# A histogram's matmuls made smaller and spread between transposes in a fused deformable-convolution and expert kernel

## The edit

Each of the 56 kept columns gets a matmul of its own, 64x64, instead of two columns in one of 128x128. In the sampling these matmuls no longer stand in two bursts of 14 behind the turns 0 and 1 (modulo 6); they stand two behind a transpose, within the turns 0, 1 and 2: 20, 18 and 18 of them. The waits for the histogram's bank move ahead of the turn's first transpose. The last segment's 56 go two behind a matmul of four `down` calls instead of in one burst before them. `hist_acc` and `hist_sb` shrink to 64x64; DVE adds the last segment and copies the result behind `outputs(22)` instead of ahead of `outputs(20)` and `outputs(21)`.

```diff
@@ -185,8 +185,8 @@
         pk_hi = sb("pk_hi", [P, PC])
         pk_void = sb("pk_void", [P, PC])
         warm = sb("warm", [P, 2])
-        hist_acc = sb("hist_acc", [P, 2 * LO])
-        hist_sb = sb("hist_sb", [P, LO])
+        hist_acc = sb("hist_acc", [LO, LO])
+        hist_sb = sb("hist_sb", [LO, LO])
         count = sb("count", [P, NT])
 
         trow = sb("trow", [P, NT, ROW])
@@ -257,7 +257,7 @@
         UNITS = NE * NSUB
         PAIR_UNIT = 29
         FIRST_UP = 36
-        HIST_SLOTS = {0: (0, 14), 1: (14, CAP // 2)}
+        HIST_SLOTS = {0: (0, 10), 1: (10, 19), 2: (19, CAP // 2)}
         CORNERS = 12
         BY_ACT = 7
 
@@ -550,18 +550,25 @@
 
             pe.wait_ge(w_in, 16 * len(PARAMS))
             pe.wait_ge(off_read, B)
-            hist = banks[7][:, 0:2 * LO]
+            hist = banks[7][0:LO, 0:LO]
 
             def turn(m):
 
                 t, g = divmod(m, 3)
                 pe.wait_ge(scaled_a, m + 1)
                 pe.wait_ge(scaled_v, m + 1)
-                for j in range(3):
-                    for c in range(4):
-                        mm = nc.tensor.matmul(banks[m % 2][:, j * P:(j + 1) * P], cell[:, t % 2, 3 * g + j, c, :], ident[:, :],
-                                              is_transpose=True, start=(c == 0), stop=(c == 3))
-                mm.then_inc(turned, 1)
+                it = m // 6 - 1
+                c0, c1 = HIST_SLOTS[m % 6] if it >= 0 and m % 6 in HIST_SLOTS else (0, 0)
+                if c1 > c0:
+                    histogram_free(it, c0)
+                for n in range(CORNERS):
+                    j, c = divmod(n, 4)
+                    mm = nc.tensor.matmul(banks[m % 2][:, j * P:(j + 1) * P], cell[:, t % 2, 3 * g + j, c, :], ident[:, :],
+                                          is_transpose=True, start=(c == 0), stop=(c == 3))
+                    if n == CORNERS - 1:
+                        mm.then_inc(turned, 1)
+                    if n >= 1 and c0 + n - 1 < c1:
+                        count_edges(it, c0 + n - 1, c0 + n)
 
             def weigh(m):
 
@@ -575,7 +582,7 @@
                 if g == 2:
                     mm.then_inc(conv_done, 1)
 
-            def count_edges(it, c0, c1):
+            def histogram_free(it, c0):
 
                 if c0 == 0:
                     pe.wait_ge(hot_ready, it + 1)
@@ -586,9 +593,11 @@
                         pe.wait_ge(t_copied, 2 * b + 2)
                     if b >= 0 and it % 4 == 2:
                         pe.wait_ge(proj_read, b + 1)
+            def count_edges(it, c0, c1):
+
                 for c in range(c0, c1):
-                    both = [onehots[:, h, 2 * c:2 * c + 2, :].rearrange("p a j -> p (a j)") for h in range(2)]
-                    mm = nc.tensor.matmul(hist, both[0], both[1], start=(c == 0), stop=(c == CAP // 2 - 1))
+                    for n in (2 * c, 2 * c + 1):
+                        mm = nc.tensor.matmul(hist, onehots[:, 0, n, :], onehots[:, 1, n, :], start=(n == 0), stop=(n == CAP - 1))
                 if c1 == CAP // 2:
                     mm.then_inc(hist_done, 1)
 
@@ -616,7 +625,7 @@
                 nc.tensor.matmul(banks[4 + f][:, :], w1_sb[:, e, f * P:(f + 1) * P], chan[:, s * 512:(s + 1) * 512],
                                  start=True, stop=True).then_inc(up_done, 1)
 
-            def down(n):
+            def down(n, c0=0, c1=0):
 
                 e = n % NE
                 pe.wait_ge(hid_ready, NF * n + NF)
@@ -627,15 +636,16 @@
                         mm = nc.tensor.matmul(banks[6][:, q * C:(q + 1) * C],
                                               hid[:, (n % 2) * NF + f, q * P:(q + 1) * P], w2_sb[:, e, f, :],
                                               start=(f == 0), stop=(f == NF - 1))
-                mm.then_inc(down_done, 1)
+                        if q * NF + f == 4 * NF - 1:
+                            mm.then_inc(down_done, 1)
+                        if c0 + q * NF + f < c1:
+                            count_edges(NSEG - 1, c0 + q * NF + f, c0 + q * NF + f + 1)
 
             pe.wait_ge(w_att_ready, 1)
             for m in range(3 * NT):
                 turn(m)
                 if m > 0:
                     weigh(m - 1)
-                if m >= 6 and m % 6 in HIST_SLOTS:
-                    count_edges(m // 6 - 1, *HIST_SLOTS[m % 6])
                 n, f = divmod(m - FIRST_UP, 3)
                 if n >= 0 and f < NF:
                     up(n, f)
@@ -656,20 +666,20 @@
             n0 = (3 * NT - FIRST_UP) // 3
             assert (3 * NT - FIRST_UP) % 3 == 0 and n0 == 20
 
-            def unit(n):
+            def unit(n, c0=0, c1=0):
                 up(n, 0)
                 up(n, 1)
-                down(n - 1)
-
-            count_edges(NSEG - 1, 0, CAP // 2)
-            unit(n0)
-            unit(n0 + 1)
+                down(n - 1, c0, c1)
+
+            histogram_free(NSEG - 1, 0)
+            unit(n0, 0, 8)
+            unit(n0 + 1, 8, 16)
             pe.wait_ge(t_normed, B)
             turn_tokens(B - 1, 0, 0)
             pe.wait_ge(t_normed_a, 1)
             turn_tokens(B - 1, 1, 1)
-            unit(n0 + 2)
-            unit(n0 + 3)
+            unit(n0 + 2, 16, 24)
+            unit(n0 + 3, 24, CAP // 2)
             pe.wait_ge(conv_read, NT - 1)
             project(B - 1, 2)
 
@@ -684,7 +694,7 @@
             pe.wait_ge(hist_copied, 1)
             hv = hist_sb[:, :].rearrange("l (i h) -> l h i", h=2)
             for h in range(2):
-                nc.tensor.matmul(banks[7][:, ROW:ROW + NT], fold[:, h, :], hv[:, h, :], start=(h == 0), stop=(h == 1))
+                nc.tensor.matmul(banks[7][:, ROW:ROW + NT], fold[0:LO, h, :], hv[:, h, :], start=(h == 0), stop=(h == 1))
             pe.wait_ge(rows_ready, B)
             nc.tensor.matmul(banks[7][:, 0:ROW], last_row[:, :], trow[:, NT - 1, :], start=True, stop=True)\
                 .then_inc(last_done, 1)
@@ -1108,9 +1118,9 @@
 
                 ve.wait_ge(hist_done, it + 1)
                 if it == 0:
-                    ins = V.tensor_copy(hist_acc[:, :], banks[7][:, 0:2 * LO])
+                    ins = V.tensor_copy(hist_acc[:, :], banks[7][0:LO, 0:LO])
                 else:
-                    ins = V.tensor_tensor(hist_acc[:, :], hist_acc[:, :], banks[7][:, 0:2 * LO], ALU.add)
+                    ins = V.tensor_tensor(hist_acc[:, :], hist_acc[:, :], banks[7][0:LO, 0:LO], ALU.add)
                 ins.then_inc(hist_read, 1)
 
             def token_rows(b, bank):
@@ -1221,14 +1231,13 @@
                                    op0=ALU.mult, op1=ALU.mult).then_inc(shift_ready, 1)
             token_norm(B - 1, 4)
             outputs(19)
-            add_counts(NSEG - 1)
             outputs(20)
             pick_pairs(pairs2, pairs1[:, :], 24, OWN - 24, False)
-            ve.wait_ge(hist_read, NSEG)
-            V.tensor_copy(hist_sb[0:LO, :], hist_acc[0:LO, 0:LO])
-            V.tensor_copy(hist_sb[LO:P, :], hist_acc[LO:P, LO:2 * LO]).then_inc(hist_copied, 1)
             outputs(21)
             outputs(22)
+            add_counts(NSEG - 1)
+            ve.wait_ge(hist_read, NSEG)
+            V.tensor_copy(hist_sb[:, :], hist_acc[:, :]).then_inc(hist_copied, 1)
             token_rows(B - 1, 2)
             V.tensor_reduce(amax_p[:, :], trow[:, :, 0:HEADS].rearrange("p i h -> p h i"), AX.X, ALU.max)\
                 .then_inc(amax_ready, 1)
```

## What the kernel has to compute

```
x: (4, 128, 32, 32) f32;  edge_index: (2, 524288) int32, nodes 0..4095
x = x + deformable_conv3x3(layernorm_channels(x))   # offsets by a conv; 9 taps, 4 gathered corners each
t = tokens(x)                                       # 4096 tokens of 128
def layer(u):                                       # u = layernorm(t)
    h = (u @ W_gat).reshape(M, 4 heads, 4 experts)
    src, dst = edge_index + self loops              # a node beyond M is clamped to M - 1 when rows are gathered
    e = leaky_relu(a_src[src] + a_dst[dst]); alpha = softmax of e over the edges of each dst
    scores = mean over heads of layernorm(segment_sum(h[src] * alpha, dst))
    w, i = softmax(top 2 of scores)
    return sum over experts e: gate_e * (gelu(u @ W1[e] + b1[e]) @ W2[e] + b2[e])
x = t + layer(u)
```

## The kernel as it stood

| | |
|---|---|
| median of 3 runs | 709.11 us (706.86 to 710.75) |
| the profiled execution, its own time | 708.94 us |
| its span in the trace | 706.9 us |
| PE busy | 560.4 us, 79% |
| DVE busy | 572.4 us, 81% |
| ACT busy | 366.1 us, 52% |
| POOL busy | 427.3 us, 60% |
| mean granted clock of PE | 0.937 |
| chain that ended last | POOL 32%, PE 27%, DVE 20%, issue 10% |

### One profiled run, no edit

How to read it: one execution, slowest core, us unless ns; L and a number is a source line. 1 busy time by engine, 2 the same in 40 slices (tenths; PEclk the granted TensorE clock), 3 DMA queues, 4 the chain that set the end, 5 groups by cost and what they waited for, 6 DMA issues and landing times.

```text
span 706.9 us, 10932 instructions
## 1 busy us (share of the span) xinstructions
PE 560.4 (79%) x3722; PEld 468.0 (66%) x3722; DVE 572.4 (81%) x1505; ACT 366.1 (52%) x1011; POOL 427.3 (60%) x401
## 2 busy tenths in 40 slices
PE   6793777665778989888898888889569999999625
PEld 4563666665767867777777677776457777677414
DVE  6857999767868779968779877866798889999897
ACT  5645875556568769666768765754221210000037
POOL 2064777787777777777777787601735666660032
PEclk9987999869989999999999999899889999999959
DMA  7756666656666766765766666501102111100003
GB/s 250 222 155 186 192 205 201 201 178 180 204 186 201 216 192 195 209 186 171 229 183 177 192 177 163 177 1 19 40 6 45 26 26 26 26 7 1 1 1 119
DMA packets 55336, 94.96 MB, mean 134 GB/s; under 512 B 19056, under 2 KB 34032, under 8 KB 55280
## 3 DMA queue, kind: packets, MB, share of 16 engines
q0 software_dynamic: 25600, 76.50, 36.9%
q1 hardware_dynamic: 29680, 17.75, 8.7%
HBM read 87.49 MB, written 6.71 MB: 133 GB/s over the span
## 4 chain that ended last, share of the span: by engine, by line
POOL 32%; PE 27%; DVE 20%; issue 10%; DMA 6%; ACT 3%; SPq 0%; DVEq 0%; POOLq 0%; ACTq 0%
POOL arena L446 32%; PE bank L708 12%; DMA arena<-cells,idx_i 4%; PE bank L699 3%; PE bank L541 3%; PE bank L627 3%; DVE x_tok L1500 3%; PE bank L562 2%; PE bank L616 2%; DVE padded L1307 2%; DVE arena L1061 2%; DVE padded L1159 1%; ACT arena L830 1%; DVE keys L1145 1%; DVE kept L1143 1%
## 5 line engine op out<-in xcount | busy, mean ns | idle before, releaser
L446 POOL DMA_INDIRECT arena<-cells,idx_i x288 | 323.0, 1122 | 127.3 <-issue 85.0
L830 ACT ACTIVATE arena<-arena,corner_w 128x128 f32<-128x128 f32 x672 | 206.7, 389 | 111.3 <-DMA arena<-cells,idx_i 111.2
L562 PE MATMUL bank<-ident,arena 128*128 128x128 f32 x1152 | 155.7, 288 | 83.2 <-ACT arena L830 62.8
L562 PEld LDWEIGHTS bank<-ident,arena 128*128 128x128 f32 x1152 | 134.3, 148 | 118.3 <-ACT arena L830 92.6
L1061 DVE TENSOR_TENSOR arena<-arena,corner_w 128x640 f32<-128x640 f32 x96 | 79.1, 823 | 61.1 <-DMA arena<-cells,idx_i 60.5
L464 POOL DMA_INDIRECT padded<-src_rows,pk_src x80 | 89.0, 1112 | 56.6 <-DVE act_gate L1322 30.9
L708 PE MATMUL bank<-scratch,arena 128*128 128x320 f32 x320 | 91.9, 443 | 10.4 <-DVE scratch L1290 10.4
L708 PEld LDWEIGHTS bank<-scratch,arena 128*128 128x128 f32 x320 | 60.6, 194 | 39.6 <-DVE scratch L1290 14.7
L573 PE MATMUL bank<-dcnw_sb,scratch 128*128 128x128 f32 x576 | 85.0, 287 | 0.0
L573 PEld LDWEIGHTS bank<-dcnw_sb,scratch 128*128 128x128 f32 x576 | 77.2, 204 | 0.0
L627 PE MATMUL bank<-w_sb,scratch 128*128 128x128 f32 x512 | 64.8, 281 | 10.8 <-DVE arena L1103 9.9
(11 more groups left out here) (238 smaller groups left out, 638.0 us busy)
## 6 DMA issues: line engine op xcount, KB each, us to landing
arena<-cells,idx_i POOLq DMA_INDIRECT x288, 3.7
scratch<-in_L_ffn_edge_index_dram SPq DMA_DIRECT2D x32, 128.0 KB, 2.2
padded<-lo_rows SPq DMA_DIRECT2D x8, 320.0 KB, 3.2
chan<-in_x_dram SPq DMA_DIRECT2D x4, 512.0 KB, 5.2
cells<-n_tok SPq DMA_DIRECT2D x4, 512.0 KB, 4.0
out_dram<-chan SPq DMA_DIRECT2D x8, 256.0 KB, 2.0
cells<-n_tok SPq DMA_DIRECT2D x4, 448.0 KB, 4.7
padded<-src_rows,pk_src POOLq DMA_INDIRECT x80, 2.6
```

Source lines behind the costliest of these rows:

```text
L446: nc.gpsimd.indirect_dma_start(cell[:, u, k, :, :].rearrange("p c f -> p (c f)"), None, squares[t // TB], bass.IndirectOffsetOnAxis(ap=idx ...
L562: mm = nc.tensor.matmul(banks[m % 2][:, j * P:(j + 1) * P], cell[:, t % 2, 3 * g + j, c, :], ident[:, :], is_transpose=True, start=(c == 0 ...
L830: ins = nc.scalar.activation(cell[:, u, k, c, :], cell[:, u, k, c, :], ACT.Copy, scale=corner_w[:, t, k, c:c + 1])
```

## Measured

The kernel became slower: 777.59 us median over all runs (762.62 to 781.15), against 709.0 us before. The profiled execution took 765.48 us, its span is 763.5 us against 706.9.

The account below looks back on a forecast made before the run. The prediction took POOL's issue of gathers to pace the sampling. It summed 709.1 us, 1.3 us behind the sampling and 1.1 us (near the low end of 1 to 3 us) to 711.5 us, range 706 to 718 us.

Parts of the forecast that it names:

- the price of a pair: TensorE in the sampling: two 64-column matmuls cost 60 to 90 ns, adding 0 to 12 us over sixteen segments.
- The worst case: Small matmuls between transposes cost as much as a full one, giving 720 us; slower by over 0.5% had chance 0.36.
- how much reaches the end: Sampling: a tenth of what the change adds to TensorE reaches the end, 1 to 3 us.
- The units behind the sampling: 20 of the last 28 pairs lie where TensorE runs without a gap until the projection: 1.3 us more.
- Moving the sum on DVE: Costs nothing: DVE idles 1.01 us before reading the projection, longer than the addition and the copy.
- The waits moved ahead of the transposes: Six turns in the sampling wait for a read of bank 7, put at under 1 us each.
- the spreading: Pairs among a turn's twelve transposes delay the signal freeing the gather's buffer by 0.6 to 0.9 us in half the turns.
- way to faster: Pairs hide under transposes' weight loads, POOL waits less, about 5 us go, to 704 us; faster by over 0.5%: 0.12.

## Afterwards

### Why the prediction was wrong

**The main cause.** TensorE stops overlapping its work each time it goes from matmuls with 128 columns of weights to matmuls with 64 and back, and loses 0.26 us for the way there and back between f32 transposes: the load of the next weights starts 0.25 us after the transpose ahead of it, and with weights 128 columns wide together with it. The change does this 28 times for each of 16 segments, so 448 times, 448 x 0.26 = 116 us, and TensorE's busy time rose by 122.9 us. About half of this reached the end in the profiled execution: 51.1 us were lost in the sampling and 6.4 behind it, and the rest fell into time in which TensorE had idled. With the same 56 matmuls in the same places but weights 128 columns wide, a transpose and its pair took 0.20 us instead of 0.44, and the kernel 712.13 us instead of 777.59. With the 64x64 matmuls kept but put back into two bursts it took 708.81 us. The Trainium skill, page "TensorEngine Tiling (Array Packing)", section "Key Properties", says that changing the tiling mode drains TensorE; under "Available Configurations" it lists a width of 64 as such a mode, and none of 96. The traces agree: 0.22 us for a transpose and a pair with weights of 96 columns, 0.44 us with 64. That the narrow matmuls run in this mode is inferred from that; no row of the profile names it.

**The step that failed: the price of a pair.** The prediction took 60 to 90 ns for two small matmuls, from full ones in a burst, and called it an estimate. That is right for small matmuls among their like: 65 ns. It is wrong where they stand: 0.33 us behind a transpose, 0.38 behind a plain f32 matmul. The rows used were all of matmuls of one width in a row, so none could show what a change costs. The worst case was bounded in the same way, by letting a small matmul cost as much as a full one (720 us); the size was put in doubt, never the change itself.

**The step after it: how much reaches the end.** POOL's issue of gathers paced the sampling, and I let a tenth of TensorE's added time through, a share that no row gave. That a little is free was right: with half as many changes the kernel took 716.77 us. But it is not a fraction, it is a threshold. In the first six of the sampling's sixteen segments TensorE had idled 36.7 us of the 120 from 80 to 200 us, some 7.5 us a segment; 28 changes add 7.3 us, just less, and nothing was lost there. In the last ten the experts' matmuls fill in, and TensorE idled 3.4 us per segment of 26.1; the same 7.3 us is more than that, and TensorE paces the stage. A segment took 30.8 us, 4.7 more. Of this 7.3 - 3.4 = 3.9 us are the changes themselves, and 0.4 us is what TensorE still idles. The other 0.4 us fits the clock: from 260 to 460 us the granted clock was 0.93 instead of 0.97, so TensorE spent more of that time at 1.2 GHz instead of 2.4. Where it did, the spacing of transposes with a pair was 0.65 us instead of 0.44 (490.25 and 490.90 us in the trace).

**The units behind the sampling.** I expected 1.3 us from 20 pairs at 65 ns on the path. By the traces these units took 6.4 us more. Twenty pairs at 0.38 are 7.6 us, less some 0.7 us of TensorE's old idle time there, 2.14 us, that the first eight pairs had not filled (an estimate: eight pairs at 0.38 us stand in place of a burst of 1.56). The path was read rightly and the price was the wrong one again.

**What held.** Moving the sum on DVE cost nothing: the copy ends at 542.86 us and DVE still idles before it reads the projection at 543.53. The waits moved ahead of the transposes and the spreading cost little as well: both are in the kernel with 128-column weights, whose ratio to the kernel before is 1.003 (0.999 to 1.008). The prediction's way to faster, pairs hidden under the transposes' weight loads, was not seen in any run: even with weights of 128 columns two matmuls behind each transpose added 0.09 us, more than the 0.056 us of one full-size matmul, and POOL's waits for TensorE stayed at 8.9 us, before 9.7.

**What stays open.** How much of the whole loss is the clock's. The granted clock of the changed kernel differs from run to run, from 0.928 at 762.62 us to 0.901 at 780.65 us, so it goes with the spread; the trace is of an execution of 765.48 us, and the 12 us between it and the median are in no trace. Why the clock was lower, though the records show TensorE busy 99% of the time from 260 to 460 us, was not tested; with half the changes it was 1.00 at the same busy time. Why a change of width costs more beside f32 matmuls than among bf16 ones was not tested either.

### What to carry to other kernels

Before matmuls are made smaller and woven into others, look at the columns of their weights: keep them wide (96 and 128 were tried here, beside 64), or keep the narrow ones together in bursts. Cost a matmul by the spacing of starts in the sequence in which it will stand, not in a burst of its own kind. And where another engine paces a stage, write down how long TensorE idles per round there, and do so for each part of the stage, since it can differ (7.5 and 3.4 us here): in this kernel added time below that was free, and what went beyond it was paid in full.

### What the runs showed of the hardware

- Going from 128 to 64 columns of weights and back cost 0.26 us between f32 transposes, the same for a group of two and of four, 0.31 us between plain f32 matmuls, and 0.22 us among bf16 matmuls alone. Some 0.11 us of each is the way out.
- At such a change the load of the next weights started 0.25 us after the start of the transpose ahead of it; with equal widths it started together with it.
- Between 128 and 96 columns it cost next to nothing: a transpose with a pair took 0.22 us, with full weights 0.20.
- 64x64 bf16 matmuls in a burst start every 32 ns, 128x128 ones every 56 ns, so two small ones (65 ns) cost a little more than one full one.
- The empty time is hidden in "busy": each record looks as long as ever (210 ns on average against 226), and PE shows 99% busy. The spacing of the starts shows it, and the growth of busy time (122.9 us) for the same work.
